# Score halves of a key tile together, maxima products in twos around the value products

**Profiler page.** How to read it: one execution, slowest core, us unless ns; L and a number is a source line. 1 busy time by engine, 2 the same in 40 slices (tenths; PEclk the granted TensorE clock), 3 DMA queues, 4 the chain that set the end, 5 groups by cost and what they waited for, 6 DMA issues and landing times. The chain is left out here.

```text
span 3785.5 us, 59592 instructions
## 1 busy us (share of the span) xinstructions
PE 3363.3 (89%) x20276; PEld 2171.2 (57%) x20277; DVE 2334.9 (62%) x3751; ACT 1611.9 (43%) x2024; POOL 403.4 (11%) x517
## 2 busy tenths in 40 slices
PE   6999999999999999969867999999999970799975
PEld 3433333333333333346547999999999970466644
DVE  4789989898989899548874444343444412344437
ACT  3277767676767677813222322232232220222210
POOL 1100000000000000011200111111111105100026
PEclk9799999999999999989988999999999975899987
DMA  4731111112212110030000000000000043111113
GB/s 144 181 88 29 30 30 29 30 29 54 33 31 38 29 30 17 4 120 1 0 0 24 0 0 0 0 0 0 0 0 0 0 151 116 49 46 44 44 51 115
DMA packets 84884, 150.48 MB, mean 40 GB/s; under 512 B 16464, under 2 KB 53584, under 8 KB 81104
## 3 DMA queue, kind: packets, MB, share of 16 engines
q1 hardware_dynamic: 75088, 121.76, 13.0%
q0 software_dynamic: 9600, 26.23, 2.1%
HBM read 104.41 MB, written 52.69 MB: 42 GB/s over the span
## 5 line engine op out<-in xcount | busy, mean ns | idle before, releaser
L536 DVE TENSOR_REDUCE top<-scores 128x1 f32<-128x512 f32 (+1 forms) x2080 | 1278.5, 675 | 154.2 <-PE scores L588 150.1
L516 ACT ACTIVATE probs<-scoresT 128x1024 f32<-128x1024 f32 x1024 | 995.4, 1021 | 377.5 <-PE scoresT L606 375.1
L588 PE MATMUL scores<-kst,qst 48*128 48x512 f32 (+1 forms) x2080 | 792.2, 464 | 46.9 <-DVE top L536 10.9
L588 PEld LDWEIGHTS scores<-kst,qst 48*128 48x128 f32 x2080 | 364.2, 191 | 730.6 <-DVE top L536 680.7
L606 PE MATMUL scoresT<-qst,kst 49*128 49x512 f32 x2048 | 621.0, 435 | 21.2 <-issue 18.8
L620 PE MATMUL outT<-probs,vstage 128*32 128x512 f32 x4096 | 558.5, 618 | 0.2
L606 PEld LDWEIGHTS scoresT<-qst,kst 49*128 49x128 f32 x2048 | 304.9, 189 | 53.3 <-issue 23.6
L1160 DVE COPY attn<-B 128x1024 f32<-128x1024 f32 x32 | 39.2, 1224 | 208.5 <-PE B L1285 208.5
L1707 DVE TENSOR_TENSOR m_h<-m_first,e_b 128x512 f32<-128x512 f32 x72 | 49.8, 691 | 180.8 <-PE m_first L1754 180.8
L468 POOL COPY vstage<-values 128x272 f32 (+1 forms) x32 | 13.8, 431 | 1358.5 <-PE outT L620 1358.4
L620 PEld LDWEIGHTS outT<-probs,vstage 128*32 128x32 f32 x4096 | 81.2, 108 | 132.8 <-issue 128.9
(11 more groups left out here) (277 smaller groups left out, 5165.1 us busy)
## 6 DMA issues: line engine op xcount, KB each, us to landing
kst<-k_parts SPq DMA_DIRECT2D x192, 128.0 KB, 4.3
qst<-q_parts SPq DMA_DIRECT2D x192, 64.0 KB, 3.7
e_w<-in_L_ffn_W SPq DMA_DIRECT2D x3, 4096.0 KB, 25.5
sorted_x<-in_zeros SPq DMA_DIRECT2D x1, 9216.0 KB, 33.4
m_x<-sorted_x SPq DMA_DIRECT2D x72, 128.0 KB, 2.0
sorted_y<-m_y POOLq DMA_DIRECT2D x72, 128.0 KB, 2.0
q_parts<-probs SPq DMA_DIRECT2D x16, 512.0 KB, 4.4
k_parts<-probs SPq DMA_DIRECT2D x16, 512.0 KB, 4.9
```

Source lines behind the costliest of these rows:

```text
L516: nc.scalar.activation(probs[:, kt % RING, 1024 * half:1024 * half + 1024], scoresT[:, half], ACT.Exp).then_inc(p_ready, 1)
L536: v.reduce_max(top[:, par, c, n + (cols.start > 0), copy:copy + 1], scores[:, max_bank(k), cols], AX.X).then_inc(m_used, 1)
L588: nc.tensor.matmul(scores[:, max_bank(k), cols], qst[rows, j % RING, P * c:P * c + P], kst[rows, j % RING, 512 * n + cols.start:512 * n + ...
```

**Timings so far.**

| | before |
|---|---|
| median of three runs, us | 3790.68 (3780.91 to 3791.91) |
| profiled execution, its own time, us | 3787.2 |
| its span in the profile, us | 3785.5 |
| TensorE matmul busy, us | 3363.3 (89%) |
| VectorE busy, us | 2334.9 (62%) |
| ScalarE busy, us | 1611.9 (43%) |
| maxima products (L588), us | 792.2, x2080 |
| their reductions (L536), us | 1278.5, x2080 |
| key scores (L606), us | 621.0, x2048 |
| exponentials (L516), us | 995.4, x1024 |
| value products (L620), us | 558.5, x4096 |

**Task.**

```python
Q, K, V = (proj(Wq, bq), proj(Wk, bk), proj(Wv, bv))   # (B, 16, 2048, 16) each
logits = jnp.einsum('bhqd,bhkd->bhqk', Q, K) / scale
...
attn = jax.nn.softmax(logits, axis=-1)
out = jnp.einsum('bhqk,bhkd->bhqd', attn, V)
```

**Patch.** TensorE's body goes by key tiles: both score halves, then the maxima products of two slots, then the value product, then the maxima products of the other two slots. Before, the order by slots was half 0 and a maxima product, the value product and a maxima product, half 1 and a maxima product, a maxima product alone. On ScalarE the copy of the previous pair's output moves from behind the first exponential of the tile to behind the second one.

```diff
-                            if kt == LAG - 1 and half == 0 and not is_first(r, j):
+                            if kt == LAG - 1 and half == 1 and not is_first(r, j):
                                 take_out(s - 1, (j + 1) % 2, 2 * r + (j - 1) // 2)
...
-                    for n in range(4 * TPB):
-                        kt, item = n // 4, n % 4
-                        if item % 2 == 0:
-                            key_scores(s, j, kt, item // 2)
-                        elif item == 1 and kt >= LAG:
-                            weigh_values(s, j, kt - LAG)
-                        elif item == 1 and not is_first(r, j):
-                            weigh_values(s - 1, j - 1, TPB + kt - LAG)
-                        while done < (n + 1) * OPS // (4 * TPB):
+                    def maxima(slots):
+                        nonlocal done
+                        while done < slots * OPS // (4 * TPB):
                             more, k = 1 + (done + LEAD) // OPS, (done + LEAD) % OPS
                             if not is_last(r, j + more, PAIRS + (k <= TURN_AFTER)):
                                 max_step(s + more, r, j + more, k)
                             done += 1
+
+                    for kt in range(TPB):
+                        key_scores(s, j, kt, 0)
+                        key_scores(s, j, kt, 1)
+                        maxima(4 * kt + 2)
+                        if kt >= LAG:
+                            weigh_values(s, j, kt - LAG)
+                        elif not is_first(r, j):
+                            weigh_values(s - 1, j - 1, TPB + kt - LAG)
+                        maxima(4 * kt + 4)
```

**Outcome.** The edit hardly moved the run time (+0.28%).

| | before | after |
|---|---|---|
| median, us (9 runs each) | 3783.18 | 3794.7 (3788.14 to 3800.08) |
| ratio to before, 95% interval | | 1.0028 (1.0015 to 1.0042) |
| profiled execution: span, us | 3785.5 | 3786.7 |
| a quiet pair of the attention, us (mean of 19) | 43.73 | 44.04 |
| the ten other pairs of the same stretch, us in sum | 475.4 | 474.9 |

What follows compares the result with a forecast made beforehand. The prediction took a loop through VectorE, 2.70 us a tile before and after, to set the pace. Only the turn added time, some 0.12 us a pair or 4 us over 32 pairs, giving 3794 us, range 3775 to 3811.

Steps and rivals of the forecast that it cites:

- The pace of a tile: Score stage: a loop through VectorE, 0.53 + 0.62 + 0.13 + 0.42 + 1.00 = 2.70 us a tile, stays 2.70 after the change.
- the exponentials keep their room: ScalarE's exponentials in the score stage: they lag further after the change but keep their room; no size given.
- The turn: Turn of the maxima, once a pair, now ahead of a value product: nothing to 0.3 us more, likeliest 0.12, 4 us in all.
- The way to be faster: Pairing products hides their 0.13 us hand-over or trims 0.05 us in 512 tiles: 25 us, 3766 us; faster by over 0.3%: 0.2.
- The likeliest outcome of the prediction: Whole kernel: time within 0.3% of before, chance 0.54; slower by over 0.3% had 0.26, faster by over 0.3% 0.2.

**Why the prediction was right, and where its size was off.**

**The pace of a tile: right.** The prediction said that a tile is set by a loop (the first maxima product behind a value product, its reduction on VectorE, the fourth product that waits for that bank, the next value product) and that the change leaves this loop at 2.70 us. It measured 2.71 after the change. Halving each reduction's columns (one run of each order) brought the tile to 2.44 us in the old order and 2.43 in the new one: the loop was the limit, and TensorE, with hardly an idle moment in the rows, was not. That the exponentials keep their room held too: TensorE's waits for them in the attention came to 1.5 us before and 2.4 after. The Trainium skill, Perfetto Trace Analysis, "Identifying the Most-Contended Engine", says that matmul busy time is a poor measure of how near a kernel is to its limit, since matmuls are pipelined. This case agrees: TensorE was busy for 1328.7 of the 1410 us from 230 to 1640 us before the change, and yet a shorter reduction on VectorE shortened the tile by 0.26 us.

**The turn: right place, too small a size.** The prediction named one thing that differs, the turn of the maxima (a transpose of 0.33 us, once in 16 tiles), which the change moves from behind a value product to in front of one, and gave it nothing to 0.3 us a pair, 0.12 us in the likeliest case, 4 us in all. It measured 0.31 us for a pair away from the loop's head (44.04 against 43.73), 10 us in all, just past the upper end of that span. This is the main cause of the measured 0.28%. In front of the turn TensorE now waits 0.38 us (11.8 us over 30 turns; before the change no turn in the same stretch waited) for the reduction that frees its bank, with a short reduction and the pair's maximum queued on VectorE ahead of it, and the next value product waits behind the turn. With the turn put back behind the value product, and ScalarE's copy of it half a tile later, the changed kernel takes 43.57 us a pair and 0.9986 of the time before; with the turn put in front of a value product in the old order, by a shift of one slot and nothing else, a pair takes 44.03 us and shows the same 0.38 us wait. The step that was mis-sized is the price of the turn: the prediction said that it would stand behind the reductions it needs, but gave no working for its 0.12 us. The rows show a second loop through VectorE that makes the tile of the pair's last, short product 0.7 us longer than the same tile without the turn (3.03 us after the change, 2.32 with the turn put back). In its old place it made its tile 0.32 us longer than an ordinary one (3.02 against 2.70), and the change also saves 0.12 us where a short product now comes last before a value product (2.58 against 2.70), which the prediction left out: 0.71 - 0.32 - 0.12 = 0.27 us, against 0.26 read over four tiles of one pair in each profile. The remaining 0.04 us of the 0.31 a pair are not placed.

**The way to be faster: not in the loop.** The prediction's counter-case was that products in twos trim the loop of every tile by 0.05 us. In ordinary tiles they trim nothing. With the maxima products one slot earlier, so that the turn stands behind the values again, and ScalarE's copy of it half a tile later, the tile with the turn takes 2.80 us instead of 3.02, and that kernel was 0.19% faster than before (3777.42 us). How much of this is the new order's and how much the copy's was not tried. So the new order with the turn behind the values has a small gain, and the change as made gave more than that away by where the turn fell.

**The time itself came nearer than the reasoning.** The forecast 3794 us was 3.3 us above the time before as it was then known, 3790.68 us. Nine runs put the time before at 3783.18 and the time after at 3794.7, so the difference was 11.5 us. A time before that was 7.5 us too high and a rise that was 8.2 us too small cancelled, which is luck. The likeliest outcome of the prediction, a change within 0.3%, holds for the ratio 1.0028, but its interval reaches 1.0042.

**What to carry to other kernels.**

Where products rotate through few banks, follow the bank: which product waits for which reduction, and what stands between them in the issue order. Reordering other work inside such a loop moved nothing here, however busy the engine looked, but a rare operation with waits of its own (here the turn, once in 16 tiles) held up the work behind it. When a loop is re-cut, look up where each rare operation falls and whether one slot earlier or later lets its wait run beside something else; here a shift of one slot, with one copy on ScalarE half a tile later, took the ratio from 1.0028 to 0.9981.

**What the runs showed of the hardware.**

**The head of a loop and the clock.** Each time the program goes back to the head of its loop over four pairs, a pair takes some 4 to 7 us longer, in all seven kernels profiled. The kernel before with its maxima products shifted by one slot shows it best; TensorE's rows:

```profile
540.06 0.80 PE L606 MATMUL scoresT<-qst,kst 49*128 49x512 f32 x2 [3.58 <-issue]
...
541.22 1.93 PE L620 MATMUL outT<-probs,vstage 128*32 128x512 f32 x8
...
545.97 1.94 PE L620 MATMUL outT<-probs,vstage 128*32 128x512 f32 x8
```

and the same kernel by windows of 5 us (busy time of TensorE's matmuls, its weight loads, VectorE, ScalarE and GpSimd, then the granted clock, the DMA share and GB/s):

```profile
530.00:535.00 5.00, 4.86 (x32) 1.74 (x30) 4.79 (x8) 3.88 (x4) 0.00 (x0) 1.00 0.01 2
535.00:540.00 5.00, 1.15 (x6) 0.37 (x4) 2.52 (x5) 1.02 (x1) 0.00 (x0) 0.85 0.41 98
540.00:545.00 5.00, 4.85 (x18) 1.73 (x19) 1.78 (x3) 1.68 (x2) 0.00 (x0) 0.50 0.88 144
...
560.00:565.00 5.00, 5.00 (x22) 2.15 (x20) 2.48 (x4) 1.94 (x2) 0.00 (x0) 0.50 0.00 0
565.00:570.00 5.00, 4.93 (x32) 2.04 (x28) 4.48 (x8) 3.69 (x4) 0.00 (x0) 0.92 0.01 2
```

TensorE stood still for 3.58 us, then the granted clock was 0.50 (1.2 GHz, the lower of its two levels) until about 566 us, although TensorE was busy all the while; the value products took 1.93 us instead of 1.07. This pair and the one behind it took 51.17 and 50.16 us, some 13 us above two quiet ones. In the changed kernel a longer wait, 4.28 us up to 906.82 us, was followed by the lower clock until about 920 us only, and its two pairs took 50.78 and 45.77 us, some 8.5 us above quiet ones. So the stall itself was 3.58 of 13 us in the one case and 4.28 of 8.5 in the other; how long the clock stayed down differed from one head to the next, and the shorter of these two stalls had the longer stay. The Trainium skill, TensorE: Matmul & The Clock Gate, "What's actually happening", gives the same two levels; the trace agrees in its 0.50 and 1.00. What TensorE waits for at the head is marked "issue", so the profile does not show it. Between 536 and 541 us five packets of the two DMA queues for instructions start; from 500 to 1400 us there are 116, one in some 8 us. The Trainium skill, Runtime: NRT & Kernel Launch, "Instruction fetch mechanics", says that a taken branch to code outside the fetched pages stalls the engine until a DMA has brought it; the packets fit that, but no run here shows whether it is the cause.
